# Contiguous transposed one-hot, and degrees counted by eight bf16 matmuls, in a two-layer graph network

### Which function is being tuned?

```python
# layer 0
msg = concatenate([x[src], edge_attr]) @ W_msg.T + b_msg
msg_sum = segment_sum(msg, dst); deg = segment_sum(1, dst)
h_neigh = where(deg > 0, msg_sum / maximum(deg, 1), 0)
x = layernorm(x + relu(concatenate([x, h_neigh]) @ W_app.T + b_app))
# layer 1
h = relu(concatenate([x[src], x[dst]]) @ W1 + b1)
w = sigmoid(h @ W2 + b2)
attended = x + segment_sum(w * x[src], dst)
x = layernorm(x + layernorm(attended) * gamma + beta)
```

### What does the change do?

It does three things. The transposed one-hot is written and read in memory order (edge by edge, tile by tile) where it was written with a stride; for that, the relative positions of a group are stored in the order tile, partition instead of partition, tile, which is now done by a strided write of `rel_nat` in the prologue. The reduction of the eight one-hots to `S_sum` is dropped. The degrees are counted by eight accumulating bf16 matmuls with a column of ones, on the upper 16 bits of each f32 element of the one-hots. (The branch for edges that do not fit into windows, which does not run here, changes alike.)

```diff
-        S_sum = sb("S_sum", [P, SLOTS, W])
+        onesb = sb("onesb", [P, 1], BF16)
+        S_top = S.bitcast(BF16)
...
+                nc.vector.memset(onesb[:, :], 1.0)
...
-                nc.vector.tensor_scalar(rel_nat[:, :], dst_f[:, :], base[:, 0:1], None, ALU.subtract).then_inc(dve_pro, 1)
+                nc.vector.tensor_scalar(rel_nat[:, :].rearrange("g (j p) -> g p j", j=TILES),
+                                        dst_f[:, :].rearrange("g (p j) -> g p j", j=TILES),
+                                        base[:, 0:1], None, ALU.subtract).then_inc(dve_pro, 1)
...
+        def counted(u, psum):
+
+            for j in range(TILES):
+                last = nc.tensor.matmul(psum[0:1, 2 * W:3 * W], onesb[:, 0:1], S_top[:, u, j, 1:2 * W:2],
+                                        start=j == 0, stop=j == TILES - 1)
+            return last
...
-                    dve.wait_ge(s_ready, g + 1)
-                    nc.vector.tensor_reduce(S_sum[:, u, :], S[:, u, :, :].rearrange("p j w -> p w j"), AX_X,
-                                            ALU.add).then_inc(sum_ready, 1)
...
-                    pe.wait_ge(sum_ready, g + 1)
-                    nc.tensor.matmul(ps_agg[u % 2][0:1, 2 * W:3 * W], ones[:, 0:1], S_sum[:, u, :], start=True, stop=True)
+                    counted(u, ps_agg[u % 2])
...
-                    nc.vector.tensor_scalar(ST[:, u, :, :].rearrange("w j p -> w p j"),
-                                            rel_bc[:, u, :].rearrange("w (p j) -> w p j", j=TILES),
+                    nc.vector.tensor_scalar(ST[:, u, :, :].rearrange("w j p -> w (j p)"), rel_bc[:, u, :],
                                             iota_p[:, 0:1], None, ALU.is_equal).then_inc(st_ready, 1)
```

More of the change, by code:

```diff
@@ L189, in build @@
         pad_in = sem("pad_in")
-        rel_done, s_ready, sum_ready, agg0, acc0 = (sem(n) for n in ("rel_done", "s_ready", "sum_ready", "agg0", "acc0"))
+        rel_done, s_ready, agg0, acc0 = (sem(n) for n in ("rel_done", "s_ready", "agg0", "acc0"))
         x_in = sem("x_in")
@@ L1059, in step @@
                             done.then_inc(s_ready, 1)
-                            dve.wait_ge(s_ready, n + 1)
-                            nc.vector.tensor_reduce(S_sum[:, 0, :], S[:, 0, :, :].rearrange("p j w -> p w j"), AX_X,
-                                                    ALU.add).then_inc(sum_ready, 1)
                             dve.wait_ge(agg0, n + 1)
@@ L1084, in step @@
                                                      S[:, 0, j, :], start=j == 0, stop=j == TILES - 1)
-                            pe.wait_ge(sum_ready, n + 1)
-                            nc.tensor.matmul(ps_agg[0][0:1, 2 * W:3 * W], ones[:, 0:1], S_sum[:, 0, :], start=True,
-                                             stop=True).then_inc(agg0, 1)
+                            counted(0, ps_agg[0]).then_inc(agg0, 1)
                     groups(pe, step)
```

### What does the profiler show before the change?

The page is one execution under the profiler, slowest core; times in us unless marked ns, Lnnn a source line. Parts: engine busy times, 40 slices in busy tenths (PEclk is TensorE's granted clock), DMA queues, the critical chain, the costliest instruction groups (busy, mean ns, idle before and its releaser), DMA issues.

```text
span 2362.9 us, 38679 instructions
## 1 busy us (share of the span) xinstructions
PE 1595.6 (68%) x10412; PEld 1417.3 (60%) x10412; DVE 1550.6 (66%) x5926; ACT 119.4 (5%) x320; POOL 1780.2 (75%) x1672
## 2 busy tenths in 40 slices
PE   4777877776787778674666666666666666666664
PEld 3666666665566667563565656565655656665654
DVE  6566575666656665645577776777677767777776
ACT  2000000000000000000000000000000000000000
POOL 7777777777777777773777787778777777777773
PEclk9777698778877877876787777777777777777786
DMA  4334343434444333423444444444444444444441
GB/s 120 118 117 125 107 132 109 125 116 123 118 118 122 118 115 115 125 87 90 119 130 125 121 120 128 124 126 124 126 126 122 125 124 125 121 124 125 122 123 49
DMA packets 190044, 279.26 MB, mean 118 GB/s; under 512 B 78062, under 2 KB 123269, under 8 KB 190006
## 3 DMA queue, kind: packets, MB, share of 16 engines
q0 software_dynamic: 66560, 163.68, 24.4%
q1 hardware_dynamic: 103752, 100.66, 14.5%
q10 hardware_dynamic: 19693, 14.48, 2.3%
HBM read 263.98 MB, written 14.69 MB: 118 GB/s over the span
## 4 chain that ended last, share of the span: by engine, by line
POOL 53%; issue 19%; PE 16%; DMA 8%; DVE 1%; POOLq 0%; ACT 0%; DVEq 0%
POOL ring L204 27%; POOL ring L798 26%; PE ps L891 6%; DMA ring<-table,src_slot 5%; PE ps_agg L688 4%; PE ps L893 3%; DMA ring<-in_x_dram,src_slot 3%; PE ps_agg L904 1%; PE ps L467 0%; PE ps L469 0%; DVE S L856 0%; POOLq L314 0%; PE ps L468 0%; DMA q_parts<-q_blk 0%; DVE stats L322 0%
## 5 line engine op out<-in xcount | busy, mean ns | idle before, releaser
L798 POOL DMA_INDIRECT ring<-table,src_slot x832 | 979.0, 1177 | 286.8 <-issue 251.2
L204 POOL DMA_INDIRECT ring<-in_x_dram,src_slot x832 | 800.3, 962 | 259.3 <-issue 253.2
L891 PE MATMUL ps<-ring,ident 128*128 128x128 f32 x1664 | 524.7, 410 | 419.5 <-DMA ring<-table,src_slot 419.5
L688 PE MATMUL ps_agg<-S,ring 128*128 128x128 f32 x3328 | 526.6, 328 | 241.0 <-DMA ring<-in_x_dram,src_slot 234.3
L688 PEld LDWEIGHTS ps_agg<-S,ring 128*128 128x128 f32 x3328 | 495.5, 238 | 279.0 <-DMA ring<-in_x_dram,src_slot 253.4
L891 PEld LDWEIGHTS ps<-ring,ident 128*128 128x128 f32 x1664 | 378.6, 280 | 437.2 <-issue 394.0
L893 PE MATMUL ps<-q_win,ST 128*128 128x128 bf16 x2496 | 370.0, 274 | 0.0
L569 DVE SCALAR_TENSOR_TENSOR act_out<-ps,bcast 128x128 f32<-128x128 f32 x832 | 198.9, 298 | 229.1 <-PE ps L893 228.6
L893 PEld LDWEIGHTS ps<-q_win,ST 128*128 128x128 bf16 x2496 | 288.2, 130 | 35.3
L827 DVE TENSOR_SCALAR ST<-rel_bc,iota_p 128x1024 bf16<-128x1024 bf16 x104 | 260.6, 2509 | 0.1
L856 DVE TENSOR_SCALAR S<-iota_w,rel,weight 128x128 f32<-128x128 f32 x832 | 224.0, 357 | 5.6 <-ACT weight L575 3.8
(11 more groups left out here) (112 smaller groups left out, 1038.7 us busy)
## 6 DMA issues: line engine op xcount, KB each, us to landing
ring<-in_edge_attr_dram SPq DMA_DIRECT2D x103, 512.0 KB, 3.4
rel_bc<-rel_rows SPq DMA_DIRECT2D x104, 256.0 KB, 3.4
ring<-in_x_dram,src_slot POOLq DMA_INDIRECT x832
ring<-table,src_slot POOLq DMA_INDIRECT x832
q_win<-q_parts SPq DMA_DIRECT2D x104, 96.0 KB, 2.1
table<-tab_blk ACTq DMA_DIRECT2D x26, 242.0 KB
q_parts<-q_blk ACTq DMA_DIRECT2D x26, 181.5 KB
src_slot<-in_src_dram SPq DMA_DIRECT2D x206, 4.0 KB, 1.5
```

The lines of the kernel that those rows point to most:

```text
L204: nc.gpsimd.indirect_dma_start(out=ring[:, u, j * D:(j + 1) * D], out_offset=None, in_=x, in_offset=bass.IndirectOffsetOnAxis(ap=src_slot[ ...
L688: last = nc.tensor.matmul(ps_agg[u % 2][:, at:at + W], ring[:, u, lhs_at + j * D:lhs_at + (j + 1) * D], S[:, u, j, :], start=j == 0, stop= ...
L798: nc.gpsimd.indirect_dma_start(out=ring[:, u, 2 * j * D:2 * (j + 1) * D], out_offset=None, in_=table, in_offset=bass.IndirectOffsetOnAxis( ...
L891: nc.tensor.matmul(cols, ident[:, :], ring[:, u, (2 * j + 1) * D:(2 * j + 2) * D], start=True, stop=False)
```

### How fast was the old version?

| | before |
|---|---|
| Timed runs | 2357.73 us median (2357.71, 2357.73, 2360.64) |
| Span of the profiled execution | 2362.9 us |
| Mean granted TensorE clock | 0.787 |
| GpSimd busy | 1780.2 us (75%) |
| TensorE matmul busy | 1595.6 us (68%) |
| VectorE busy | 1550.6 us (66%) |
| ScalarE busy | 119.4 us (5%) |
| Chain that ended last | GpSimd 53%, issue 19%, TensorE 16%, DMA 8%, VectorE 1% |

### What happened to the run time?

Faster: a run takes 7.5% less time than it did.

| | before | after |
|---|---|---|
| Time, median | 2358.57 us (2357.71 to 2360.64) | 2182.09 us (2180.37 to 2182.67) |
| Span of the profiled execution (its own time) | 2362.9 us | 2179.9 us (2181.5 us) |
| Mean granted TensorE clock | 0.787 | 0.819 |
| GpSimd busy | 1780.2 us | 1600.4 us |
| VectorE busy | 1550.6 us | 1155.1 us |

The ratio of the times is 0.9255, with a 95% interval of 0.9242 to 0.9268. These are the groups of the kernel after that answer to the earlier trace rows, with the transposed one-hot (L834) and the counting matmuls (L567) beside them. L805 is the gather of layer 1, L205 that of layer 0, L696 the sums of layer 0.

The account below looks back on a forecast made before the run. The prediction took GpSimd's issue of gathers as the bound. From 2357.7 us it took 171 for gathers and added 2, 2 and 3 us, giving 2193.7, called 2190 us, between 2168 and 2222 us.

Parts of the forecast that it names:

- the surplus of the gather of layer 1 over that of layer 0 (179 us): Layer 1: gathers take 1177 against 962 ns, over 832 gathers 179 us, caused by the strided one-hot beside them.
- 8 us of it would remain: Layer 1: gathers beside the contiguous one-hot still lose 0 to 0.29 us per group; 8 us taken, so minus 171 us.
- The 2 us for the prologue: Prologue: strided write of relative positions grows from 0.75 to about 2.5 us before a store the first block awaits.
- The 2 us for the counting in layer 0: Layer 0: eight bf16 matmuls per group, at most 1.4 us, mostly fit into TensorE's waits; worth 0 to 3 us.
- giving up the reduction on VectorE: Dropped VectorE reduction: on no path that set the end, since GpSimd did not wait for it; 0 us.
- the 3 us put aside for it: Layer 1: TensorE must keep up with groups of about 10.3 instead of 11.9 us; expected to, with some 3 us lost.
- the sum of 2193.7 us: Whole kernel: 2357.7 - 171 + 2 + 2 + 3 us, called 2190 because the three additions were upper guesses.
- the additions of 7 us: Added costs: 2 us in the prologue, 2 us for layer 0's counting, 3 us for TensorE in layer 1.
- The rival named in the prediction: Long gather stays 2.87 us and counting slows layer 0 by 0.1 us a group: 2370 us; slower had chance 0.02.

### Why was the prediction right?

Main cause, shown: the gain is the time for which GpSimd's gathers of layer 1 were blocked by one VectorE operation, the transposed one-hot, once in nearly every one of 104 groups (102 gathers of over 2 us before, none after). GpSimd issues the gathers back to back in both layers (0.30 us between two) and sets the pace: in the kernel before, GpSimd made up 53% of the chain that ended last and issue gaps 19%. With the contiguous one-hot alone the kernel took 2182.06 us, as with the whole change (2182.09 us); with the counting alone it took 2357.8 us, as before (ratio 0.9987, 0.9973 to 1.0). The mean gather of layer 1 fell from 1177 to 960 ns, times 832 that is 180.5 us.

Point by point:

- That the surplus of the gather of layer 1 over that of layer 0 (179 us) is what can be won, and that it comes from the one-hot beside it, was right: 180.5 us were won.
- That 8 us of it would remain, because gathers would lose up to 0.29 us beside a contiguous operation, was a little too much, and what can be won was put a little too low. The one-hot took 0.485 us and single gathers lose up to 0.43 us beside it. Measured against layer 0, nothing remains (960 against 963 ns). But a gather that nothing holds takes about 954 ns, and layer 0's own mean lies a little above that; against 954 ns the surplus was 186 us (not 179) and 5 us of it remain (not 8), which gives the 180.5 us where the prediction had 171.
- The 2 us for the prologue were too much. The strided write there took 2.50 us instead of 0.75 us, as forecast, and held up one gather for 2.92 us. But GpSimd's next wait shrank from 5.28 to 3.99 us, and the next gather started only 0.4 us later, at 34.59 instead of 34.23 us. With the counting alone, where that write is not strided, it started at 34.47 us, so even the 0.4 us need not come from it.
- The 2 us for the counting in layer 0 did not come. Eight of the bf16 matmuls take 0.66 us in the mean (68.2 us over 104 groups; 1.4 us was the bound used) where the f32 matmul took 0.40 us, and layer 1's first gather starts no later than before (1093.45 against 1094.82 us).
- That giving up the reduction on VectorE (about 200 us of its busy time) is worth 0 us was right: GpSimd never waited for it.
- That TensorE would keep up in layer 1 was right, and the 3 us put aside for it were not needed. It still waited 265.4 us for gathers before the transposes of the gathered rows (419.5 us before), and GpSimd's gap stayed at 0.3 us.

So the sum of 2193.7 us was 11.6 us too long: the gathers gave 9.5 us more than forecast and the additions of 7 us did not come, while the median time fell by 4 us less than the gathers did, from a start 0.9 us higher (2358.6 us). Rounding down to 2190 left 8 us. The mechanism was right; only these sizes were off. The most useful step was to take the price of the operation not from its own length but from the engine that it blocks. By VectorE's own time it looked harmless, since VectorE was busy for only 874 of the 1231 us of layer 1.

The rival named in the prediction, that the long gather is tied to what the one-hot reads or to its element count and that the counting would push TensorE past GpSimd in layer 0, is out. With the same 1024 elements of the same kind the mean gather fell from 1177 to 960 ns, and the counting alone changed nothing (2357.8 us). The loss changed with the operation's length and form. The loss of a group is eight times the mean gather less the 954 ns of the run in which no gather was blocked by the one-hot (the last line; there and in the line above it one run each):

| transposed one-hot, 1024 elements in each partition | its length | mean gather | loss of a group |
|---|---|---|---|
| tensor and scalar, contiguous | 0.485 us | 960 ns | 0.05 us |
| tensor and scalar, read with a stride of 16 bytes | 1.14 us | 1027 ns | 0.58 us |
| tensor and scalar, written with a stride of 256 bytes | 2.51 us | 1177 ns | 1.78 us |
| two tensors, written with that stride | 4.72 us | 1360 ns | 3.25 us |
| tensor and scalar, that stride, 127 of the 128 rows of 8, the last row apart | 4.73 us | 954 ns | 0 |

The last line tells what blocks when the operation has one tensor and a scalar: not the strided write and not the length, but the form in which VectorE runs it, which this line leaves (by the odd number of rows or by reading them as one flat run; that was not separated). The stride only made the operation five times as long. The loss grew far more than that, from 0.05 to 1.78 us: beside the operation of 0.485 us a gather took over 1 us in 45 of the groups, beside the one of 2.51 us in 102.

### What carries over to other kernels?

Where GpSimd issues gathers without a pause, its gathers are the first thing to look at for a blocked engine: compare the mean gather of two stages, and if one is longer, look in the timeline for the long gather and the VectorE operation beside it. Write that operation contiguously, even if a small array has to be reordered once for it; a strided read on the other side is the second best (2237.6 us here), and a form that blocks nothing but runs ten times as long moves the bottleneck to VectorE and gives up much of the gain (2292.6 us). Work taken off an engine that nobody waits for buys nothing, here 200 us of VectorE time for 0 us.

### What did the runs show of the hardware?

- A bf16 comparison of 1024 elements for each of 128 partitions took 0.485 us contiguous, 1.14 us with a read stride of 16 bytes, 2.51 us with a write stride of 256 bytes, and at that write stride 4.7 us on two tensors or, on one tensor, with 127 of its 128 rows of 8. The last two are about twice the third: 4.65 ns an element for the 127 rows against 2.45 ns. That fits an operation that works on two halves at once when it can. The Trainium skill, VectorE: DVE Perf Modes, What auto-detection actually checks, says that the mode with two ports needs a single source and outermost dimensions that are both even or equal; 128 rows, and 127 rows read as a flat run of 1016, behave as it says.
- While the form with one tensor and a scalar ran, all rows in one instruction, it held gathers past its end, and by how much differed. A gather begun from 0.59 us before to 0.05 us after the start of the operation of 2.51 us or 1.14 us ended 0.11 to 0.13 us after it, but for four at the one of 1.14 us, which ended 0.82 to 0.84 us after it. One begun 0.18 to 0.62 us inside ended 0.28 to 0.33 us after the operation of 2.51 us, but 0.82 to 0.85 us after that of 1.14 us; why these two differ, no run shows. Beside the contiguous operation of 0.485 us a held gather ended 0.12 or 0.82 us after it. One begun 0.63 us or more before the operation was not held. A pair of the kernel before that shows the 0.32 us:

```profile
1888.25 0.94 POOL L798 DMA_INDIRECT ring<-table,src_slot  x1 [0.30 <-issue]
1888.97 2.50 DVE L827 TENSOR_SCALAR ST<-rel_bc,iota_p 128x1024 bf16<-128x1024 bf16 x1
1889.50 2.29 POOL L798 DMA_INDIRECT ring<-table,src_slot  x1 [0.30 <-issue]
```

- With two tensors, most gathers begun before or just with the operation went through unhindered, and one begun 0.18 us or more inside ended 0.29 to 0.34 us after it. With 127 rows nothing was delayed. The Trainium skill, SBUF — State Buffer, Who interferes with whom, has the first form as a lock on a pair of ports shared by VectorE and GpSimd, held for the whole instruction, and the second as contention on reads alone; the traces agree with both in what is held. It also says that whoever issues first gets the pair, and there they differ: a gather begun up to 0.59 us before the one-hot was the one that waited, while the one-hot took its 2.50 us.
